# Six places for key blocks, operands streamed between the others, x and half the weight loads on other queues, and a reordered prologue

## The diff under test

Key blocks get six places instead of three (kt_lo and kt_hi; q has one buffer instead of two), and the first three blocks are loaded during the last 26 weight tiles. In a down group the 12 tiles with streamed operands stand at positions 2, 5 and 8 of every ten instead of at the end, the latent ones first. The staging tile tmp has four buffers instead of two. x is loaded by GpSimd's queue instead of SyncE's, into three half-row buffers instead of four, one row block every 7 tiles for the first 49 blocks and every 10 for the rest. From tile 9 on, odd weight tiles are loaded by ScalarE's queue. In the prologue, the constants of the attention are computed between the row tiles, the square root's use stands later in VectorE's program, the first four weight tiles are cast between the row tiles, the first row tile is loaded in four pieces, and xn is stored to xn_scr at tiles 120 to 240 instead of at once. The core of the diff:

```diff
+DOWN_SEQ = []
+for i_ in range(40):
+    s_ = sum(1 for k_ in range(i_) if k_ % 10 in (2, 5, 8))
+    DOWN_SEQ.append(("s", s_) if i_ % 10 in (2, 5, 8) else ("r", i_ - s_))
+
+
+X_START = [4 + 7 * i_ for i_ in range(49)]
+while len(X_START) < NXT:
+    X_START.append(X_START[-1] + 10)
...
-        XO0 = XR0 + 4 * 8192
+        XO0 = XR0 + 3 * 8192
         TM0 = XO0 + 2 * 4096
-        SQ0 = TM0 + 2 * 4096
+        SQ0 = TM0 + 4 * 4096
...
-        xr = at("xr", XR0, [128, 4, 2048], F32)
+        xr = at("xr", XR0, [128, 3, 2048], F32)
         xout = at("xout", XO0, [128, 2, 2048], BF16)
-        tmp = at("tmp", TM0, [128, 2, 1024], F32)
...
-        q = at("q", H0, [128, 2, 8, 1024], BF16)
-        att = at("att", H0 + 32768, [128, 33280], BF16)
-        v = at("v", H0 + 32768 + 66560, [128, 4, 4, 512], BF16)
-        ost = at("ost", H0 + 32768 + 66560 + 16384, [128, 4, 512], F32)
-        kt = at("kt", XR0, [128, 3, 8, 512], BF16)
-        ld = at("ld", XR0 + 24576, [128, 2, 2, 1024], F32)
+        q = at("q", H0, [128, 8, 1024], BF16)
+        att = at("att", H0 + 16384, [128, 33280], BF16)
+        v = at("v", H0 + 16384 + 66560, [128, 4, 4, 512], BF16)
+        kt_lo = at("kt_lo", XR0, [128, 3, 8, 512], BF16)
+        kt_hi = at("kt_hi", H0 + 16384 + 66560 + 16384, [128, 3, 8, 512], BF16)
...
+
+            return (kt_lo if n % 6 < 3 else kt_hi)[:, n % 3]
...
+            kind, k = DOWN_SEQ[i]
+            if kind == "s" and k < 8:
+                return fc2_t[g * 8 + k]
+            return down_t[g * 32 + (k if kind == "r" else N_RES + k - 8)]
...
+            def load_keys(n, c):
+
+                hd, blk = n // 16, ORDER[n % 16]
+                e.dma_start_transpose(
+                    out=kt(n)[:, c],
+                    in_=xbf_scr[blk * 512:(blk + 1) * 512, (hd * 8 + c) * 128:(hd * 8 + c + 1) * 128],
+                ).then_inc(d_k[n % 6], 16)
...
             for t in range(3, NT):
-                load_weight(t)
-                if t == 3:
-
-                    e.wait_ge(t_tr, 32)
-                i, o = x_slots(t, 4 if t > 3 else X_STEP)
-                if t == 3:
-                    load_x(0)
-                elif o == 0 and i > 0:
-                    load_x(i)
-                if t >= 2 and streamed(t - 2) is not None:
-                    load_moving(streamed(t - 2))
-            for t in (NT, NT + 1):
-                load_moving(streamed(t - 2))
-            for s in range(2):
-                e.wait_ge(d_xbf[s], 16 * NXT)
-            for hd in range(4):
-                for bi, blk in enumerate(ORDER):
-                    n = hd * 16 + bi
-                    if n >= 3:
-                        e.wait_ge(t_sc, 4 * (n - 2))
-                    for c in range(8):
-                        e.dma_start_transpose(
-                            out=kt[:, n % 3, c],
-                            in_=xbf_scr[blk * 512:(blk + 1) * 512, (hd * 8 + c) * 128:(hd * 8 + c + 1) * 128],
-                        ).then_inc(d_k[n % 3], 16)
+                if t < 8 or t % 2 == 0:
+                    load_weight(t)
+
+                u = t - 1
+                if u >= DN_T and streamed(u) is not None:
+                    load_moving(streamed(u))
+
+                u = t - (NT - 26)
+                if u == 0:
+                    e.wait_ge(v_xn, 2 * NXT)
+                    for s in range(2):
+                        e.wait_ge(d_xbf[s], 16 * NXT)
+                if 0 <= u < 24:
+                    load_keys(u // 8, u % 8)
+            e.wait_ge(t_rel, NT)
+            for n in range(3, 64):
+                if n >= 6:
+                    e.wait_ge(t_sc, 4 * (n - 5))
+                for c in range(8):
+                    load_keys(n, c)
...
-            for t in range(8):
-                own_norm(t)
...
+            for t in range(8):
+                own_norm(t)
+                if t > 0:
+                    own_evict(t - 1)
+                if t >= 4:
+                    cast(t - 4)
+            own_evict(7)
...
                     k = 2 * g + b
-                    if k > 0:
-                        e.wait_ge(d_y[0], 16 * k)
-                        e.wait_ge(v_s, 2 * k)
+                    if k > 1:
+                        e.wait_ge(d_y[2 * b], 16 * g)
+                        e.wait_ge(v_s, 2 * (k - 1))
                     else:
                         e.wait_ge(v_h, 32)
-                    e.copy(tmp[:, 0], P[sub][:]).then_inc(a_fr, 1)
+                    e.copy(tmp[:, 2 * b], P[sub][:]).then_inc(a_fr, 1)
...
-                if t < NT:
+                if 4 <= t < NT:
                     cast(t)
+                u = t + 3
+                if 8 <= u < NT and u % 2 == 1:
+                    e.wait_ge(a_cast, u - 2)
+                    e.dma_start(out=w_raw[:, u % 3], in_=weight_src(u)).then_inc(d_w[u % 3], 16)
+                i, o = x_slots(t - 2)
+                if o == 2:
+                    e.wait_ge(v_xvar, i + 1)
+                    e.sqrt(rt[:], ve[:]).then_inc(a_xsqrt, 1)
...
             for t in range(10):
                 if t < 8:
                     own_stats(t)
-                if 1 <= t < 9:
-                    own_evict(t - 1)
...
                 if 2 <= t:
                     route(t - 2)
                 if 3 <= t:
                     route_copy(t - 3)
+                if t < 8:
+                    own_root(t)
+                if 1 <= t < 9:
+                    own_evict(t - 1)
+                if t == 2:
+                    binds()
+                if t == 4:
+                    bind_alpha()
             route_copy(7)
+            bind_rest()
...
-            e.wait_ge(v_rw, 8)
             for name, g, t0, n in GROUPS:
                 part(t0, 0)
                 for i in range(1, n):
                     part(t0 + i, 0)
+                    if t0 + i == 1:
+                        spread(7)
+                        e.wait_ge(v_rw, 8)
                     part(t0 + i - 1, 1)
...
-                        e.wait_ge(d_k[nb % 3], 128 * (nb // 3 + 1))
...
+            def load_x(n):
+
+                e.dma_start(out=xr[:, n % 3], in_=x_full[n // 2 * 128:(n // 2 + 1) * 128, n % 2 * 2048:(n % 2 + 1) * 2048]
+                            ).then_inc(d_x[n % 3], 16)
+
+
+            e.wait_ge(t_tr, 32)
+            for n in range(3):
+                load_x(n)
+
+            def store_own(k):
+                e.wait_ge(a_tr, 24)
+                e.wait_ge(v_tr, 8)
                 e.dma_start(out=xn_scr[8 * k:8 * k + 8].rearrange("c p t -> p c t"), in_=xn[:, 8 * k:8 * k + 8]).then_inc(d_q, 16)
...
-                        e.dma_start(out=y_scr[g * 4 + sub], in_=tmp[:, sub % 2]).then_inc(d_y[sub % 2], 16)
+                        e.dma_start(out=y_scr[g * 4 + sub], in_=tmp[:, sub]).then_inc(d_y[sub], 16)
 
             def load_q(hd):
-                e.dma_start(out=q[:, hd % 2], in_=xn_scr[hd * 8:hd * 8 + 8].rearrange("c p t -> p c t")).then_inc(d_ql[hd % 2], 16)
+                if hd > 0:
+                    e.wait_ge(t_sc, 64 * hd)
+                e.dma_start(out=q[:], in_=xn_scr[hd * 8:hd * 8 + 8].rearrange("c p t -> p c t")).then_inc(d_ql, 16)
...
-                if o in (6, 8):
-                    hh = (o - 6) // 2
+                if o in (4, 5):
+                    hh = o - 4
                     e.wait_ge(v_xn, 2 * i + hh + 1)
                     e.dma_start(out=xbf_scr[i * 128:(i + 1) * 128, hh * 2048:(hh + 1) * 2048], in_=xout[:, hh]).then_inc(d_xbf[hh], 16)
+                    if 2 * i + hh + 3 < 2 * NXT:
+                        load_x(2 * i + hh + 3)
+                if t in (120, 160, 200, 240):
+                    store_own((t - 120) // 40)
```

More of the change, by code:

```diff
@@ L52, with x_slots @@
     ATT_OFF.append(ATT_OFF[-1] + 1024 - 16 * j_)
-def x_slots(t, ahead=0):
-    u = t + ahead - X_FIRST
-    return (u // X_STEP, u % X_STEP) if 0 <= u < NXT * X_STEP else (None, None)
+def x_slots(t):
+    if not X_START[0] <= t < X_START[-1] + 7:
+        return None, None
+    i = max(i for i in range(NXT) if X_START[i] <= t)
+    return i, t - X_START[i]
 def build_program():
@@ L166, in build_program, with kt @@
         bank = lambda b: half(P[b // 2], b % 2)
+        def kt(n):
+            return (kt_lo if n % 6 < 3 else kt_hi)[:, n % 3]
         d_vec, d_gate, d_core, g_iota = sm("d_vec"), sm("d_gate"), sm("d_core"), sm("g_iota")
-        v_const, v_asum, t_asum, v_bind = sm("v_const"), sm("v_asum"), sm("t_asum"), sm("v_bind")
+        v_const, v_asum, t_asum, v_alpha = sm("v_const"), sm("v_asum"), sm("t_asum"), sm("v_alpha")
         v_chain = sm("v_chain")
-        d_xo = [sm(f"d_xo{i}") for i in range(8)]
+        d_xo, d_x0 = [sm(f"d_xo{i}") for i in range(8)], [sm(f"d_x0{i}") for i in range(4)]
         v_ovar, a_osqrt, v_ostat, a_onorm = sm("v_ovar"), sm("a_osqrt"), sm("v_ostat"), sm("a_onorm")
@@ L182, in build_program @@
         d_hl, d_mv = sm("d_hl"), [sm(f"d_mv{i}") for i in range(3)]
```

(199 more changed lines are left out.)

50 lines of the change are left out of this document (14 added, 36 removed).

## The program it belongs to

```python
xn = layernorm(x)
# attention, 4 heads of 1024: Q, K, V are xn times a vector of signs and a scale
scores = einsum('bthd,bshd->bhts', xn * q_bind, xn * k_bind) * scale
attn = where(causal, sigmoid(scores * 4), 0)
a = einsum('bhts,bshd->bthd', attn, xn * v_bind)
# feed-forward: a wide path and a latent path with one expert matrix
h = relu(xn @ up_w) ** 2                         # 4096 -> 8192
lat = xn @ fc1_w                                 # 4096 -> 2048
moe = (lat @ expert_w) * sum(top_k(xn @ gate_w, 2))
f = layernorm(h @ down_w + moe @ fc2_w)          # 8192 and 2048 -> 4096
out = x + a + f
```

## Where the time went without the edit

| | before |
|---|---|
| time, median of 3 runs (us) | 3775.34 (3756.95 to 3793.09) |
| the profiled execution: its time / span of its slowest core (us) | 3763.64 / 3762.1 |
| spans of the 8 cores (us) | 3727.2 to 3762.1 |
| TensorE (PE) busy | 3377.1 us, 90% |
| VectorE (DVE) / ScalarE (ACT) / GpSimd (POOL) busy | 29% / 28% / 6% |
| moved by DMA | 861.09 MB, mean 229 GB/s |

### Its profile

How to read it: one execution, slowest core, us unless ns; L and a number is a source line. 1 busy time by engine, 2 the same in 40 slices (tenths; PEclk the granted TensorE clock), 3 DMA queues, 4 the chain that set the end, 5 groups by cost and what they waited for, 6 DMA issues and landing times.

```text
span 3762.1 us, 46749 instructions; the slowest of 8 cores (3727.2 to 3762.1 us)
## 1 busy us (share of the span) xinstructions
PE 3377.1 (90%) x17434; PEld 1629.4 (43%) x17434; DVE 1072.6 (29%) x1938; ACT 1047.4 (28%) x1173; POOL 208.4 (6%) x356
## 2 busy tenths in 40 slices
PE   4799999999999998989889898898689879789788
PEld 3344444444444443434334343343345445445444
DVE  6132433323323312332323323221313113113113
ACT  5233333333333332332323223232210210210210
POOL 0000100000000000000000000000001001001001
PEclk6899999999999999999999999999899889999899
DMA  6877877677877887788887888867668667677545
GB/s 198 247 250 249 269 253 253 241 243 241 268 259 255 276 276 273 252 279 274 271 275 247 271 263 272 273 223 221 145 146 240 136 140 238 138 147 236 114 122 179
DMA packets 537103, 861.09 MB, mean 229 GB/s; under 512 B 300784, under 2 KB 366336, under 8 KB 518448
## 3 DMA queue, kind: packets, MB, share of 16 engines
q1 hardware_dynamic: 422144, 620.88, 54.6%
q0 software_dynamic: 47152, 170.11, 13.0%
q10 hardware_dynamic: 67584, 67.12, 6.2%
HBM read 669.20 MB, written 121.63 MB: 210 GB/s over the span
## 4 chain that ended last, share of the span: by engine, by line
PE 66%; SPq 16%; DMA 13%; issue 2%; DVE 2%; ACT 1%; POOL 0%; DVEq 0%; ACTq 0%; POOLq 0%; PEldq 0%
PE P L771 53%; SPq L282 16%; PE P L822 11%; DMA mv<-moe_scr 4%; DMA mv<-h_scr 2%; PE P L813 2%; DMA w_raw<-fc_t 2%; DMA xbf_scr<-xout 1%; DMA v<-xbf_scr 1%; DVE st L469 1%; DMA y_scr<-tmp 1%; DMA w_raw<-down_t 1%; ACT w_bf L318 0%; DMA kt<-xbf_scr 0%; DMA core<-core_col 0%
## 5 line engine op out<-in xcount | busy, mean ns | idle before, releaser
L318 ACT CAST w_bf<-w_raw 128x1024 bf16<-128x1024 f32 x672 | 700.6, 1044 | 1581.8 <-PE P L771 1352.0
L771 PE MATMUL P<-xn,w_bf 128*128 128x512 bf16 x5120 | 1115.2, 381 | 20.9 <-ACT w_bf L318 20.3
L771 PEld LDWEIGHTS P<-xn,w_bf 128*128 128x128 bf16 x5120 | 502.8, 98 | 632.9 <-issue 35.2
L813 PE MATMUL P<-q,kt 128*128 128x512 bf16 (+29 forms) x3072 | 504.9, 328 | 154.2 <-DMA kt<-xbf_scr 148.0
L771 PE MATMUL P<-hres,w_bf 128*128 128x512 bf16 x2048 | 449.8, 381 | 19.8 <-DVE tmp L579 15.0
L822 PE MATMUL P<-att,v 128*128 128x512 bf16 (+27 forms) x3072 | 455.1, 310 | 4.1 <-DMA v<-xbf_scr 2.6
L771 PE MATMUL P<-mv,w_bf 128*128 128x512 bf16 x1536 | 362.8, 393 | 92.4 <-DMA mv<-moe_scr 72.9
L813 PEld LDWEIGHTS P<-q,kt 128*128 128x128 bf16 x3072 | 275.3, 102 | 384.7 <-issue 204.9
L406 ACT ACTIVATE att<-P 128x1024 bf16<-128x1024 f32 (+51 forms) x256 | 151.2, 604 | 827.9 <-PE P L813 827.6
L822 PEld LDWEIGHTS P<-att,v 128*128 128x128 bf16 x3072 | 261.2, 98 | 197.3 <-issue 5.8
L771 PE MATMUL P<-hrel,w_bf 128*128 128x512 bf16 x1536 | 337.3, 380 | 6.4 <-ACT w_bf L318 4.2
(11 more groups left out here) (101 smaller groups left out, 956.3 us busy)
## 6 DMA issues: line engine op xcount, KB each, us to landing
xr<-x_full SPq DMA_DIRECT2D x128, 1024.0 KB, 8.8
w_raw<-up_t SPq DMA_DIRECT2D x256, 512.0 KB, 5.0
w_raw<-down_t SPq DMA_DIRECT2D x256, 512.0 KB, 5.6
w_raw<-fc_t SPq DMA_DIRECT2D x128, 512.0 KB, 6.0
xbf_scr<-xout POOLq DMA_DIRECT2D x128, 512.0 KB, 6.9
v<-xbf_scr ACTq DMA_DIRECT2D x128, 512.0 KB, 5.6
mv<-moe_scr SPq DMA_DIRECT2D x64, 512.0 KB, 5.0
xo<-x_own SPq DMA_DIRECT2D x16, 1024.0 KB, 11.4
```

Source lines behind the costliest of these rows:

```text
L318: e.copy(w_bf[:, t % 4], w_raw[:, t % 3].rearrange("p (k n) -> p k n", k=2)).then_inc(a_cast, 1)
L771: m = e.matmul(half(P[sub], hf), w_bf[:, t % 4, kk, sub * 128:(sub + 1) * 128], moving(t, kk, hf), start=(i == 0 and kk == 0), stop=(final ...
L813: m = e.matmul(P[idx % 4][:, lo:hi], kt[:, nb % 3, c, jj * 128:(jj + 1) * 128], q[:, hd % 2, c, lo:hi], start=(c == 0), stop=(c == 7))
```

## Expected

TensorE was taken to bound the kernel until 1,400 us, then late streamed operands and key blocks. Gains of 130 + 80 + 25 less 20, 215 us, gave 3,560 us, between 3,490 and 3,640.

## Timing with the edit

Faster: a run takes 3.2% less time than it did.

The changed kernel takes 3645.89 us (median of 4 runs, 3635.62 to 3664.0) against 3772.58 us for the kernel before on the same chip (3756.95 to 3793.09): 127 us less, ratio 0.9683 with a 95% interval of 0.9618 to 0.9747. The profiled execution took 3655.32 us, its slowest core (core 0) 3653.8 us and its fastest 3569.4; before, the cores lay between 3727.2 and 3762.1.

What follows compares the result with a forecast made beforehand.

Steps and rivals of the forecast that it cites:

- key blocks: Attention scores: six places instead of three save three blocks, 34 us, per head, about 130 us in all.
- streamed operands: Down stage: spreading them and four staging tiles save about 80 of the 92 us TensorE waits for them.
- prologue: Before the expert matmuls: reordering, earlier casts and later stores of the own rows take 25 us off.
- late weights: First stages: x every 7 tiles instead of 10 raises demand to 282 GB/s; 20 us charged.
- The way to the other side: Until x is prepared: DMA moves no more than 256 GB/s, late weights cost 250 us, time 3,810 us; chance of slower 0.02.

## Looking back

### Why the prediction was wrong

The prediction gave 3,560 us (3,490 to 3,640): 130 us from key blocks, 80 from the streamed operands, 25 from the prologue, less 20 for late weights. The direction and the sources of the gain held; the measured 3,646 us lies 6 us above the range. Of 215 us expected, 127 came. Two terms of the sum failed. The 130 us for key blocks held no charge for the value phases of the attention, which follow each head's scores and into which the change moves loads: the values of the first three heads took 50 us more. And the charge for late weights, 20 us, was too small: the stages exp and up of the feed-forward part, between fc1 and down, took 40 us more at the median core. That the streamed operands gave more than their 80 us hid part of the miss.

**The main cause of the gain is two parts of the change, about 70 us each.** With three places for key blocks put back alone, the kernel took 3714.5 and 3718.7 us instead of 3646; with the streamed tiles put back at the group's end alone, 3716. The prologue gives 17 us more at the median core (first expert matmul at 334 us, 350 before). The faster pace of x, one row block every 7 weight tiles instead of every 10, takes back 34: with x every 10 tiles again the kernel took 3612 us. 70 + 70 + 17 - 34 = 123 us of the 127; the four prices come from different runs, and the prologue's from the median core, so this sum is a rough check. The weights' second queue is worth nothing that can be measured (3651 us without it).

**Key blocks: the size was right for the scores, but a cost was left out.** The prediction took 11.3 us per block from the chain of waits and saved three blocks, 34 us, per head. Measured, the scores of heads two to four fell by 31 us each (162, 161 and 162 us to 131, 131 and 131) and those of the first by 24: 115 us of 130. What it put at nothing is the value phase, in which the three extra blocks are read, beside the loads of v. The values of the first three heads grew from 347 to 397 us. In the profile of before the value window shows the room that was there, and the same phase after shows it used up. The columns are stretch, length, busy us of PE, PEld, DVE, ACT and POOL, TensorE's granted clock, DMA share and GB/s; first the kernel before (core 6), then after (core 0):

```profile
2795.60:2911.10 115.50, 113.69 (x769) 65.17 (x768) 26.29 (x30) 0.40 (x1) 10.74 (x20) 1.00 0.82 226
```

```profile
2744.30:2881.90 137.60, 118.72 (x771) 66.57 (x769) 29.59 (x38) 0.40 (x1) 11.73 (x21) 0.95 0.98 229
```

With three places put back alone, the waits for v fell from 37.7 to 9.7 us and the three value phases to 366 us, or to 358 us on the four cores of that run that did not pass through a stretch of lower clock. So of the 50 us some 31 to 39 are the extra key blocks. The last head, which has no next head to read for, took 129 us before and 126 after. What holds the other 11 to 19 us was not isolated, but the traces show one more load that moved into the value phases. q has one buffer instead of two, so the next head's q (2,048 KB) is loaded only when the scores are done, where before it was loaded beside them (start us, us, what; kernel before in the second head's scores, then after in the first head's values):

```profile
2914.74 0.90 POOL L888 DMA_DIRECT2D q<-xn_scr  x1
```

```profile
2746.54 0.91 POOL L949 DMA_DIRECT2D q<-xn_scr  x1 [28.67 <-issue]
```

No run took that back alone.

**Late weights: the mis-sized term.** The prediction read that 282 GB/s would be asked for where 256 GB/s had given a DMA share of 0.77, and charged 20 us. Measured, exp and up took 40 us more at the median core, at a share of about 0.92: 25 to 44 us more on six cores (1020 to 1039 us instead of 995), and 86 and 91 more on cores 1 and 0. With x every 10 tiles again the stretch took 1001 us at a clock of 1.00, and the kernel 34 us less. Three windows show what the time went to (columns as above): exp and up before (core 6), exp and up after on core 3, and 100 us of it on core 0.

```profile
353.50:1348.00 994.50, 994.50 (x4609) 450.85 (x4608) 343.84 (x571) 373.28 (x388) 63.23 (x101) 1.00 0.76 256
```

```profile
331.20:1369.80 1038.60, 1006.66 (x4610) 451.16 (x4608) 449.26 (x731) 371.99 (x399) 126.91 (x212) 0.99 0.92 289
```

```profile
500.00:600.00 100.00, 100.00 (x382) 41.44 (x381) 34.56 (x55) 33.26 (x35) 7.77 (x13) 0.81 0.89 254
```

On core 3 TensorE waited 32 us, where before it had no gap, and its matmuls took 12 us longer. After four of the waits, of 2.8 to 5.5 us, the granted clock fell from 2.4 to 1.2 GHz, for 20 us in all, which accounts for 10 of those 12 us. So the clock added about a third to what the waits cost there, and a charge that counts only the waits is too small.

Core 0 waited 47 us (30.2 for casts of late weights, 15.5 for staging tiles, the rest other), and its matmuls took 45 us longer. Some 30 of these 45 come from one stretch: on cores 0 and 1 alone the granted clock stood at 0.81 from 440 to 602 us, and (1 - 0.81) x 162 us is about 30 us. In the window above TensorE has no gap and yet runs only 382 matmuls. What lowered the clock there is open: core 0 had waited 12.5 us in the 100 us before, but the other six cores waited too and had no such stretch. It is not shown to be a price of the late weights.

The Trainium skill bears on this in two places. "DMA: Bandwidth & Descriptors", section "Queues, rings and completion order", says that each DMA engine goes round the queues that have work, a packet at a time; by that, weights on two queues should get more turns beside x's one queue than weights on one. The runs do not show it: 1035 us with two queues, 1032 with one. "HBM Reference", section "Specifications (TRN2)", gives an effective 358 GB/s per core; by that figure 282 GB/s would have fitted. The trace shows late weights at 277 to 295 GB/s by core with a share of about 0.92, so here the measured share was the better guide.

**The slowest core.** The metric is the slowest core, and the prediction reasoned with one core. Before, the eight cores lay within 35 us (3727 to 3762); after, within 84 (3569 to 3654). Of the 84 us between the slowest core and the fastest, 60 arose in exp and up (1086 against 1026 us), and half of those in the stretch at a clock of 0.81. Neighbouring cores ran alike there: 1086 and 1081 us on cores 0 and 1, 1038 and 1039 on 2 and 3, 1028 and 1026 on 4 and 5, 1031 and 1020 on 6 and 7, against 995 on every core before. With x every 10 tiles the cores lie within 23 us again (3574 to 3597).

**Streamed operands and prologue: held.** For streaming between the other tiles and two more staging tiles the prediction gave 80 us, for the reordered prologue 25. The down stage fell by 98 us at the median (1258 to 1159) and with the streamed tiles put back alone it rose to 1246. The prologue gave 17 us: transposes of the own rows wait longer for the normalised rows than before, 54.5 us against 34.1, but where the chain had three waits of 14 to 24 us for fc1 weights between 101 and 166 us, it now has one, of 12.5 us, before the first expert matmul (start us, us, what; before, then after):

```profile
101.45 23.09 DMA w_raw<-fc_t
125.79 13.59 DMA w_raw<-fc_t
140.63 24.11 DMA w_raw<-fc_t
```

```profile
209.99 12.50 DMA w_raw<-fc_t
```

**The way to the other side did not come.** The prediction's way to a slower kernel had the DMA move no more than 256 GB/s, so that late weights cost 250 us. The DMA moved 277 GB/s in exp and up on the slowest core and 293 on the fastest.

### What to carry to other kernels

A buffer that lets loads start earlier moves them into another phase: before counting its gain, read the DMA share of that phase, and charge what is already loading there. A buffer given up to make the room moves its loads too. A background stream may be pulled forward into a phase where the engine runs without a gap only up to where its loads still arrive in time; here one row block every 10 tiles cost 6 us in exp and up and one every 7 cost 40 at the median core, and the kernel was 34 us faster with every 10. When the metric is the slowest core, look at the spread of cores after the change, and at each core's granted clock by stage, before the whole spread is laid to the transfers.

### What the runs showed of the hardware that was not expected

At a DMA share of about 0.92 the eight cores no longer run alike: with the same program and the same amounts, exp and up took from 1020 to 1086 us, and still from 1020 to about 1056 if 30 us for the stretch at a lower clock are taken off cores 0 and 1. With the share at 0.87 (263 GB/s) the cores took 998 to 1003 us. The same share of 0.92 in the down stage, at 281 GB/s with x running beside it and the streamed tiles spread, went with 1164 to 1184 us by core; so the share alone does not tell whether a phase will be late.

The granted clock can also stand at 0.81, between the levels of 1.2 and 2.4 GHz, while TensorE has no gap: for some 160 us on cores 0 and 1 of the changed kernel, and around the first head's values on four cores of the kernel with three places for key blocks. In the kernel before, all eight cores ran exp and up, 995 us, without it. No run shows what brings it on.
